# Five stacked 128-row products in place of six in a cross-attention key product

## The diff under test

The 192 channels now lie as a chunk of 128 partitions and one of 64. The small chunk with its deviation and mask rows takes partitions 0 to 95, and partitions 96 to 127 of two further arrays hold its low parts (32 rows in each), against a twin copy of the key weights' high parts. Products of five stacked arrays of 128 rows replace the six of 96 and 98 rows. The standard deviation is split into a high and a low row, spread by two transfers. The low parts of the small chunk change partitions and are computed on VectorE (`split_side`); GpSimd keeps those of the large chunk. ScalarE writes the high parts with two activations for one. The exponentials and the context sum come one step later (`SUM`), and VectorE's evacuations and one shift move by a step. In the mixer the left factors go from GpSimd to VectorE, and GpSimd does the group norm's power before the first low parts of the experts' weights.

```diff
-HALF = DC // 2
-W = HALF + 1
+CH = (P, DC - P)
+SMALL = DC - P
+HEIGHT = (P, SMALL + 1)
+TWIN = (P, SMALL + 2)
+MASK_ROW = SMALL + 2
...
-MASKED = -1e27
+MASKED = -2.0 ** 90
...
-        SUM = NG + 3
+        SUM = NG + 4
...
             def spread_sd(b):
-                sp.wait_ge(sdT_evac, b + 1)
-                sp.dma_start(ctxT[b % 2][HALF:W, 1, 0:(FULL + 1) * P].rearrange("o (t p) -> o t p", p=P), sdT[:]).then_inc(sd_in[b % 2], 16)
+                sp.wait_ge(sd_rest, b + 1)
+                for part in range(2):
+                    sp.dma_start(ctxT[b % 2][SMALL + part:SMALL + part + 1, 1, 0:(FULL + 1) * P].rearrange("o (t p) -> o t p", p=P), sd_part[:, part, :].bitcast(F32)).then_inc(sd_in[b % 2], 16)
...
             def split_rest(n):   # GpSimd
-                pool.tensor_tensor(xs_low[n % 3][:, :, 0:k], ctxT[b % 2][:, :, 256 * g:256 * g + k], xs_high[n % 3][:, :, 0:k].bitcast(F32), ALU.subtract).then_inc(xs_rest, 1)
+                v, raw = xs[n % 3], ctxT[b % 2][:, :, 256 * g:256 * g + k]
+                pool.tensor_tensor(v[:, 1, 0:k], raw[:, 0], v[:, 0, 0:k].bitcast(F32), ALU.subtract).then_inc(xs_rest, 1)
+
+            def sd_low(b):
+                pool.wait_ge(sdT_evac, b + 1)
+                pool.tensor_tensor(sd_part[:, 1, :], sdT[:], sd_part[:, 0, :].bitcast(F32), ALU.subtract).then_inc(sd_rest, 1)
...
-            gate_up_low(0)
-            gate_up_low(1)
-            down_low(0)
-
             for h in range(2):
                 pool.wait_ge(gn_var, h + 1)
...
+            gate_up_low(0)
             rstd(4)
+            gate_up_low(1)
             rstd(5)
+            down_low(0)
...
             def keys(n):   # TensorE
                 pe.wait_ge(xs_rest, n + 1)
+                pe.wait_ge(xs_side, n + 1)
...
-                    for s, (x_, w_) in enumerate(((xs_high, 0), (xs_low, 0), (xs_high, 1))):
-                        for c in range(2):
-                            d = DEPTH[c]
-                            last = mm(bank[0:rows(t), key_banks(n) + i, :], x_[n % 3][0:d, c, i * P:i * P + rows(t)],
-                                      keyq[0:d, c, w_, 0:slot + 1:slot, :], s == 0 and c == 0, s == 2 and c == 1)
+                    for s, (x_, w_) in enumerate(((0, 0), (0, 1), (2, 2), (3, 3), (1, 0))):
+                        last = mm(bank[0:rows(t), key_banks(n) + i, :], xs[n % 3][:, x_, i * P:i * P + rows(t)],
+                                  keyq[:, w_, 0:slot + 1:slot, :], s == 0, s == 4)
...
+            def twin(lo, hi):   # ScalarE
+                for j in range(2):
+                    last = A(keyq[96:P, 2 + j, lo:hi, :], keyq[32 * j:32 * j + 32, 2, lo:hi, :].bitcast(F32), ACT.Copy)
+                last.then_inc(key_twin, 1)
...
             def split_high(n):   # ScalarE
-                A(xs_high[n % 3][:, :, 0:k], ctxT[b % 2][:, :, 256 * g:256 * g + k], ACT.Copy).then_inc(xs_split, 1)
+                A(xs[n % 3][:, 0, 0:k], ctxT[b % 2][:, 0, 256 * g:256 * g + k], ACT.Copy)
+                A(xs[n % 3][0:96, 2:4, 0:k], ctxT[b % 2][0:96, 1:2, 256 * g:256 * g + k].broadcast_to([96, 2, k]), ACT.Copy).then_inc(xs_split, 1)
...
+            def split_side(n):   # VectorE
+                b, g = divmod(n, NG)
+                dve.wait_ge(xs_split, n + 1)
+                k = 256 if g < NG - 1 else TAIL
+                v, side_ = xs[n % 3], ctxT[b % 2][:, 1, 256 * g:256 * g + k]
+                for j in range(2):
+                    last = V.tensor_tensor(v[96:P, 2 + j, 0:k], side_[32 * j:32 * j + 32], v[32 * j:32 * j + 32, 2 + j, 0:k].bitcast(F32), ALU.subtract)
+                last.then_inc(xs_side, 1)
...
-                if g != 2 and 0 <= u - SHIFT < groups:
+                if g not in (2, 3) and 0 <= u - SHIFT < groups:
                     shift_scores(u - SHIFT)
                 if u < groups:
                     key_sums(u)
-                if g == 2 and 2 <= b <= B + 1:
+                if g == 3 and 2 <= b <= B + 1:
                     evac_sum(b - 2)
-                if g == 3 and 2 <= b <= B + 1:
+                if g == 4 and 2 <= b <= B + 1:
                     evac_latent_out(b - 2)
                 if g == 1 and 1 <= b <= B:
                     max_diagonal(b - 1)
-                if g == 2 and 0 <= u - SHIFT < groups:
+                if g in (2, 3) and 0 <= u - SHIFT < groups:
                     shift_scores(u - SHIFT)
+                if u + 2 < groups:
+                    split_side(u + 2)
                 if u + LEAD < groups:
                     group_stats(u + LEAD)
                 if u < groups:
                     norm_scores(u)
                     running_max(u)
...
+            def left_side(lv):   # VectorE; the same operation leaves GpSimd
+                if lv == 3:
+                    dve.wait_ge(e_act, 2 * NT)
+                left = lambda v: v.rearrange("p (n s m) -> p n s m", s=2, m=1 << lv)[:, :, 0]
+                V.tensor_tensor(left(ex[:, lv, :]), left(ex[:, lv, :]), left(rkT), ALU.mult).then_inc(left_ready, 1)
```

More of the change, by code:

```diff
@@ L106, in build @@
         headsel = sb("headsel", [P, 4])
-        keyq = sb("keyq", [P, 2, 2, 5, D], F32R)
-        split_a = keyq[:].rearrange("p a b c d -> p (a b c d)")[:, 0:12 * D].rearrange("p (a b d) -> p a b d", a=6, b=2)
+        keyq = sb("keyq", [P, 4, 5, D], F32R)
+        split_a = keyq[:].rearrange("p m s d -> p (m s d)")[:, 0:12 * D].rearrange("p (a b d) -> p a b d", a=6, b=2)
         split_b = sb("split_b", [P, 6, B * T], F32R)
-        xs_high, xs_low = ([split_b[0:ROWS, k + i].rearrange("p (c k) -> p c k", c=2) for i in range(3)] for k in (0, 3))
+        xs = [split_b[:, 2 * i:2 * i + 2].rearrange("p a (c k) -> p (a c) k", c=2) for i in range(3)]
         gu_part = [[split_a[:, 2 * i + part] for part in range(2)] for i in range(2)]
@@ L121, in build @@
         ones_row = ones[0:1, :]
-        wkv = sb("wkv", [W, 2, 2 * D])
-        lnx = sb("lnx", [HALF, 4])
-        lnx_g, lnx_b = lnx[:, 0:2], lnx[:, 2:4]
+        wkv = sb("wkv", [P, 2, 2 * D])
+        lnx = sb("lnx", [P, 6])
+        lnx_g, lnx_b = lnx[:, 0:2], lnx[:, 2:6]
         cols = sb("cols", [P, 23])
@@ L156, in build @@
         oT2 = oT
-        *ctxT, at = carve(0, *[(ROWS, 2, MROW)] * 2)
+        *ctxT, at = carve(0, *[(P, 2, MROW)] * 2)
         xh0, xh1, at = carve(at, *[(P, FULL + 1, ROW)] * 2)
@@ L177, in build @@
         sdT = sb("sdT", [FULL + 1, P])
+        sd_part = sb("sd_part", [FULL + 1, 2, P], F32R)
         kss = sb("kss", [P, 2, 2, H])
@@ L184, in build @@
         side = sb("side", [P, 1922])
-        ysb, olat, yT, diag, mbc, row_max_part, _ = carve(0, (P, NPAIR, ROW), (P, NPAIR, P), (W, 2, NPAIR, P), (P, NPAIR, P), (P, D), (P, D), of=side)
+        ysb, olat, yT, diag, mbc, row_max_part, _ = carve(0, (P, NPAIR, ROW), (P, NPAIR, P), (P, 2, NPAIR, P), (P, NPAIR, P), (P, D), (P, D), of=side)
         wt, xpb, fe, _ = carve(0, (65, B * T), (32, B * T), (P, 12, NT, NE), of=side)
@@ L322, in load_turned @@
                     sp.wait_ge(xs_rest, NG * (b - 1))
-                sp.dma_start(ctxT[b % 2][0:HALF, :, 0:S], a["p_ctxT"][b].rearrange("(c p) s -> p c s", p=HALF)).then_inc(ctxT_in[b % 2], 16)
+                    sp.wait_ge(xs_side, NG * (b - 1))
+                for c in range(2):
+                    sp.dma_start(ctxT[b % 2][0:CH[c], c, 0:S], a["p_ctxT"][b][c * P:c * P + CH[c], :]).then_inc(ctxT_in[b % 2], 16)
                 if b == 0:
                     sp.wait_ge(mask_ready, 1)
-                sp.dma_start(ctxT[b % 2][W:W + 1, 1, :].rearrange("o (p m) -> o p m", m=MPIECE),
+                sp.dma_start(ctxT[b % 2][MASK_ROW:MASK_ROW + 1, 1, :].rearrange("o (p m) -> o p m", m=MPIECE),
                              mask_flat[b * P // B:(b + 1) * P // B, :]).then_inc(ctxT_in[b % 2], 16)
             def spread_sd(b):
-                sp.wait_ge(sdT_evac, b + 1)
-                sp.dma_start(ctxT[b % 2][HALF:W, 1, 0:(FULL + 1) * P].rearrange("o (t p) -> o t p", p=P), sdT[:]).then_inc(sd_in[b % 2], 16)
+                sp.wait_ge(sd_rest, b + 1)
+                for part in range(2):
+                    sp.dma_start(ctxT[b % 2][SMALL + part:SMALL + part + 1, 1, 0:(FULL + 1) * P].rearrange("o (t p) -> o t p", p=P), sd_part[:, part, :].bitcast(F32)).then_inc(sd_in[b % 2], 16)
             for dst, src in ((ident[:], a["c_ident"]), (cols[:], a["v_cols"]), (lnx[:], a["v_lnx"])):
@@ L336, in _ @@
             sp.dma_start(X[:], x_dram).then_inc(x_in, 16)
-            sp.dma_start(wkv_raw[:], a["t_Wkv"].rearrange("(c p) n -> p c n", p=HALF)).then_inc(setup_in, 16)
+            for c in range(2):
+                sp.dma_start(wkv_raw[0:CH[c], c, :], a["t_Wkv"][c * P:c * P + CH[c], :]).then_inc(setup_in, 16)
             sp.dma_start(mask_in[:], a["p_mask"]).then_inc(mask_in_sem, 16)
@@ L389, in _ @@
             sp.wait_ge(xs_rest, groups)
+            sp.wait_ge(xs_side, groups)
             sp.wait_ge(y_mm, B - 2)
@@ L398, in _ @@
             sp.wait_ge(stored, 16 * NT)
-        SETUP = 4 * 16
```

(63 more changed lines are left out.)

36 lines of the change are left out of this document (16 added, 20 removed).

## The program it belongs to

```python
xn = layernorm(x, ln_x_g, ln_x_b)               # x: context, 8 x 1601 x 192
ln = layernorm(latents, ln_l_g, ln_l_b)         # 8 x 64 x 256
q = ln @ Wq.T
kv = concatenate([xn @ Wkv.T, ln @ Wlkv.T], axis=1)
k, v = kv[..., :256], kv[..., 256:]             # 4 heads of 64
attn = einsum('bhid,bhjd->bhij', rmsnorm(q, qn_g) * 64 ** -0.5, rmsnorm(k, kn_g))
attn = softmax(where(full_mask, attn, -max))
x = x + einsum('bhij,bhjd->bhid', attn, v) @ Wo.T + bo
x = x + recurrent_mixer(layernorm(x))           # scan over 64 steps, group norm, gate
x = x + experts(layernorm(x))                   # 16 experts, top 4, and a shared one
```

## Where the time went without the edit

| | |
|---|---|
| median of 3 | 528.2 us (527.94 to 531.03) |
| profiled execution | 528.14 us, span 526.4 us |
| PE busy | 456.7 us (87%) |
| DVE busy | 372.4 us (71%) |
| POOL busy | 269.9 us (51%) |
| ACT busy | 217.5 us (41%) |
| window 200 to 250 us: PE, DVE, ACT, POOL busy | 47.76, 40.55, 26.78, 31.98 us |
| whole chain that ended last | DVE 30%, PE 29%, POOL 25%, issue 11% |

### One profiled run, no edit

One profiled execution on the slowest core, in us unless ns is written; L12 is line 12 of the kernel. 1 busy time (PEld: TensorE's weight loads), 2 busy tenths in 40 slices (PEclk: granted clock), 3 DMA queues, 4 the chain that ended last, 5 costly groups with the idle time before them and its releaser, 6 DMA issues.

```text
span 526.4 us, 6598 instructions
## 1 busy us (share of the span) xinstructions
PE 456.7 (87%) x2146; PEld 358.0 (68%) x2146; DVE 372.4 (71%) x850; ACT 217.5 (41%) x471; POOL 269.9 (51%) x261
## 2 busy tenths in 40 slices
PE   3787787998989989989989989788899787789996
PEld 0464555876877877868778768685366665678885
DVE  5746576787887888878876775533568756887776
ACT  0236443554554545654445534231053025335551
POOL 5454868659568576595685543001372232435550
PEclk9999988799999999999999979896999899989999
DMA  7705970051231501514000000920000000000001
GB/s 237 184 1 135 249 183 2 1 140 49 59 82 49 138 9 44 140 50 96 0 2 0 2 0 7 396 108 0 1 0 1 0 0 1 0 2 2 0 2 40
DMA packets 23590, 31.74 MB, mean 60 GB/s; under 512 B 2674, under 2 KB 19268, under 8 KB 23556
## 3 DMA queue, kind: packets, MB, share of 16 engines
q1 hardware_dynamic: 23556, 31.32, 21.3%
HBM read 30.69 MB, written 0.52 MB: 59 GB/s over the span
## 4 chain that ended last, share of the span: by engine, by line
DVE 30%; PE 29%; POOL 25%; issue 11%; ACT 3%; DMA 1%; SPq 0%; DVEq 0%; POOLq 0%; ACTq 0%
PE bank L565 28%; POOL kr L469 16%; DVE kss L1368 5%; DVE arena L1380 5%; DVE arena L1416 5%; POOL crs L440 3%; POOL split_b L463 2%; DVE kguard L1371 2%; DVE arena L1576 1%; DVE arena L1562 1%; DMA mask_in<-in_p_mask 1%; POOL cve L439 1%; POOL cguard L441 1%; DVE arena L1418 1%; DVE cst L1313 1%
## 5 line engine op out<-in xcount | busy, mean ns | idle before, releaser
L565 PE MATMUL bank<-keyq,split_b 96*128 96x512 f32 (+2 forms) x828 | 198.2, 390 | 14.6 <-DVE split_b L1633 9.7
L565 PEld LDWEIGHTS bank<-keyq,split_b 96*128 96x128 f32 (+2 forms) x828 | 147.3, 196 | 47.8 <-DVE split_b L1633 11.6
L469 POOL TENSOR_TENSOR kr<-kguard,neg_half 128x8 f32<-128x8 f32 (+1 forms) x56 | 87.1, 1555 | 95.4 <-DVE kguard L1371 94.9
L565 PE MATMUL bank<-arena 128*128 128x193 f32 (+4 forms) x528 | 104.7, 343 | 11.7 <-ACT arena L1116 6.9
L565 PEld LDWEIGHTS bank<-arena 128*128 128x128 f32 (+2 forms) x528 | 89.0, 198 | 24.2 <-ACT arena L1116 11.3
L1380 DVE TENSOR_TENSOR arena<-bank,kr 128x512 f32<-128x512 f32 (+1 forms) x56 | 36.6, 653 | 58.0 <-POOL kr L469 58.0
L463 POOL TENSOR_TENSOR split_b<-arena,split_b 98x512 fp32r<-98x512 f32 (+1 forms) x56 | 65.4, 1169 | 7.5 <-ACT split_b L1092 7.5
L1116 ACT ACTIVATE arena<-arena 128x512 f32<-128x512 f32 x48 | 30.2, 631 | 75.5 <-DVE arena L1416 75.5
L1109 ACT ACTIVATE arena<-bank 128x512 f32<-128x512 f32 (+1 forms) x56 | 31.5, 563 | 51.3 <-PE bank L565 51.0
L565 PE MATMUL bank<-split_b,keyq 128*128 128x512 f32 x204 | 49.6, 393 | 0.1
L565 PEld LDWEIGHTS bank<-split_b,keyq 128*128 128x128 f32 x204 | 37.5, 190 | 7.4 <-DVE split_b L1624 0.2
(11 more groups left out here) (216 smaller groups left out, 598.7 us busy)
## 6 DMA issues: line engine op xcount, KB each, us to landing
arena<-in_p_ctxT SPq DMA_DIRECT2D x8, 1200.8 KB, 8.8
arena<-in_ctx SPq DMA_DIRECT2D x16, 576.0 KB, 4.9
arena<-in_p_experts SPq DMA_DIRECT2D x1, 2688.0 KB, 18.2
arena<-in_p_experts SPq DMA_DIRECT2D x1, 2304.0 KB, 12.5
arena<-in_p_experts SPq DMA_DIRECT2D x1, 1536.0 KB, 7.1
X<-in_x SPq DMA_DIRECT2D x1, 512.0 KB, 4.1
arena<-in_t_Wlkv SPq DMA_DIRECT2D x1, 512.0 KB, 8.9
out<-arena SPq DMA_DIRECT2D x4, 128.0 KB, 1.8
```

Of the source, the lines that this page charges most:

```text
L469: pool.tensor_tensor(kr[0:r, n % 2, 0:k], kg_[0:r, n % 2, 0:k], neg_half[0:r, 0:4 * k].rearrange("p (t h) -> p t h", h=H), ALU.pow).then_i ...
L565: return nc.tensor.matmul(out_, l, r, start=start, stop=stop, skip_group_check=shared)
```

## Measured

The edit saved 1.1% of the run time.

The changed kernel takes 523.15 us in the median of 4 runs (520.81 to 524.33), against 529.15 us (527.94 to 531.03) for the kernel before in the same comparison: a ratio of 0.9888, with a 95% interval of 0.9852 to 0.9925. It is 6 us faster. Its profiled execution took 520.81 us, at the lower end of its runs, with a span of 519.0 us.

What follows compares the result with a forecast made beforehand. A loop of VectorE and GpSimd, not TensorE, was taken to set the pace. Saving 8 us there, losing 1.5 us at the start and saving 1 us in the mixer led to 520.5 us, range 511 to 530.

Steps and rivals of the forecast that it cites:

- the account of what sets the pace: From 60 to 310 us, a loop of VectorE and GpSimd, one turn 4.57 us, paces the kernel though TensorE looks full.
- the two main terms of the sum: In the loop, per batch: GpSimd's smaller subtraction saves about 1.8 us, VectorE's two added subtractions per step cost 0.7 us.
- TensorE does not set the pace: Two of twelve products leave each step, at most 27 us over 52 full steps; little of that is on the loop.
- Relief of GpSimd: GpSimd's subtraction falls from 1.29 to about 0.7 us, no longer overlapping VectorE's running maximum: about 1.8 us per batch saved.
- VectorE's subtractions: Two of 0.37 us per step fit VectorE's 0.94 us wait, except in steps evacuating sums: 0.7 us per batch lost.
- The balance of the two: GpSimd's smaller subtraction against VectorE's added ones in the loop: net 1.1 us per batch saved, over seven batches.
- the 8 predicted: Saving in the VectorE and GpSimd loop: net 1.1 us times seven batches, 8 us.
- The start: Before the loop, a longer path (low parts of the deviations, two transfers, twin copies): 1.5 us lost.
- The mixer: GpSimd's earlier group-norm power and the left factors on VectorE: 1 us saved together.

## Afterwards

### Why the prediction was right, and where its sum was not

The prediction said 520.5 us, faster; the kernel took 523.15 us against 529.15. The direction and the size held, and so did the account of what sets the pace. But the two main terms of the sum were each too small, by 1.0 and by 2.2 us a batch, and as they stand on opposite sides the total hid it: in that it was luck.

**The main cause.** The time fell because GpSimd's subtraction per group shrank from 512 to 256 columns, and it fell by only 6 us because VectorE took over the rest. Halving GpSimd's subtraction alone, with all six products kept, took the kernel before from 528.3 to 506.5 us, 21.8 us less. Taking VectorE's new subtractions out of the changed kernel took it to 508.1 us, so that they cost it 15 us. These two are nearly the whole account. Without those subtractions the changed kernel, with all else that the change brings, is 20.2 us faster than the kernel before, and the halved subtraction alone gives 21.8; the removed product, the new schedule, the longer start and the mixer together thus add nothing to it in these runs.

**TensorE does not set the pace: right.** The prediction held that little of the 27 us of removed products lies on the loop. Removing one product of six alone, and nothing else, gave 527.2 against 528.3 us. A batch stayed at 35.5 us, and VectorE's wait for GpSimd's power from 60 to 310 us stayed at 48.7 us against 48.9. A lower clock did not eat the gain: in a batch at full clock in both traces, TensorE's busy time fell from 33.3 to 31.5 us and the batch stayed at 35.37. A TensorE that is busy 95% of a window (47.76 of 50 us) was still not what the loop waited for. The exception is a short one: at half clock near 312 us of the kernel before, twelve products took 5.09 us for 3.12, and the step waited for them.

**Relief of GpSimd, put at 1.8 us a batch: too small.** This was the first mis-sized term. Halving the subtraction alone shortened the batch from 35.5 to 32.65 us, 2.8 us. The mechanism was the one named: the running maximum on VectorE fell from 952 to 693 ns, and the chain of the context scales on GpSimd started earlier. But the count was wrong. I took 0.3 us on four steps and 0.6 on one; six of the seven steps gained, between 0.34 and 0.66 us. I missed that the other half of the context scales makes a second step wait for GpSimd. The lines of before, the maximum (L1395) alone and then beside GpSimd's subtraction (L463):

```profile
207.30 0.69 DVE L1395 TENSOR_TENSOR arena<-arena 128x512 f32<-128x512 f32 x1
...
211.07 1.29 POOL L463 TENSOR_TENSOR split_b<-arena,split_b 98x512 fp32r<-98x512 f32 x1
...
211.86 1.05 DVE L1395 TENSOR_TENSOR arena<-arena 128x512 f32<-128x512 f32 x1
```

The Trainium skill, "SBUF — State Buffer", section "SBUF: two separate sides", says that VectorE with two SBUF inputs and a GpSimd instruction that reads SBUF exclude each other. The trace agrees: the maximum, with two such inputs, took 1.05 us beside the 98x512 subtraction and 0.69 us alone, and the normalisation, which reads PSUM, kept 0.69 us beside it.

**VectorE's subtractions, charged with 0.7 us a batch: far too small.** This was the second mis-sized term. Without them a batch took 32.30 us, with them 35.19, so they cost 2.9 us. The charge was meant for the steps that evacuate sums; that step alone lost 1.03 us, since it also does the shift and the subtractions ahead of the next normalisation, so that VectorE came 1.5 us after the power had ended. The rest was missing. In the step that starts with the 65-row group's power, the power to hide behind is short, 1.00 us, and beside the pair of subtractions both slow down, the power to 1.23 us and the pair to 1.28: 0.94 us went into the turn. Four of the other five steps, which were to absorb the pair at no cost, lost 0.23 to 0.32 us each; only one absorbed it. The pair takes 0.85 us there, not 0.74, and the power beside it grows from 1.64 to 1.87 us (its mean was 1772 ns with them and 1663 without).

**The move between partitions** is part of this cost and was not in the prediction. With two subtractions of the same size that stay on partitions 0 to 31, the kernel took 518.5 us. The move is thus worth 3.4 to 4.6 of the 15 us (by the ratios to before and by the medians). The other 10 to 12 us go with the subtractions themselves and were not divided further.

**The balance of the two** was predicted at 1.1 us a batch. The traces of before and after show 0.3 us in the middle batches, and 2.4 us in the first six together. What saved the total is outside them, and no term of the sum foresaw it: the last two batches gave 4.6 us. Part of that is a step of the profiled execution of before that TensorE at half clock stretched to 7.15 us; with five products and nothing else changed, these two batches were 2.0 us shorter. So the loop gave 7.0 us in the two profiled executions, close to the 8 predicted, mostly by luck. The median gain of the whole kernel is 6 us rather than the 7.4 us between the two profiled spans.

**The schedule** (exponentials and context sum one step later, evacuations moved) got no term in the sum, and it should have had one. With it undone the changed kernel takes 527.9 us, no better than before. The loop over VectorE and GpSimd takes 270 us from its first power to its last with either schedule, so the 5 us lie elsewhere. In the profiled executions the span behind the loop is 7 us longer with the old schedule, and TensorE spends about 37 us of it at half clock, against 17 with the new; from 345 to 365 us the granted clock was 0.66 and 1.00. Whether the clock is all of it, and why it differs, stays open. Undoing only the sum's step gives 555.9 us, since TensorE then waits some 4.8 us a batch for VectorE's evacuation.

**The start, put at 1.5 us lost: right.** The first power began at 50.80 us before and at 52.69 after, and at 52.98 to 53.59 in three variants of the changed kernel: 1.9 to 2.8 us lost. **The mixer, put at 1 us saved:** not shown. From the end of the 72 products ahead of it to the first product after it, the stretch of left factors, right factors and picks took 15.26 us before (396.69 to 411.95) and 17.15 after (387.68 to 404.83) in the chain of waits, 1.9 us longer as a whole with the left factors on VectorE. What the earlier group-norm power gave is not separated from the clock around it, and no run tried it alone.

### What to carry to other kernels

Find the loop that paces a stage by what each engine waited for, not by the busiest engine: here 27 us of work left an engine that was 95% busy, and 1 us came back, which is within the noise. When work moves to an engine that waits in that loop, count the wait step by step, and count what the work does to its partner's instructions; a mean wait hides the steps that have none. Two changes of program order that guard one buffer are first tried together: undoing one of two cost 33 us here, undoing both cost 5.

### What the runs showed of the hardware

- GpSimd's power on 128x8 elements took 1.64 us by itself and up to 1.87 us, in some turns 1.93, when VectorE's two-input subtractions ran beside it; with the subtractions out, its mean returned to 1663 ns. The slowing goes both ways: beside a power on 65x4 elements (1.23 us, 1.00 by itself) two VectorE subtractions took 1.28 us, not 0.85.
- A float32 subtraction of 256 columns took 0.42 us on VectorE in the median on 32 partitions, and 0.41 on 97; one of 65 columns on 32 partitions took 0.22. Here the columns set the time and the partitions did not.
- Two VectorE instructions on the same starting partitions overlapped by about 0.08 us; around one that reads or writes other starting partitions they did not.
- Executions of one kernel tend to spread with TensorE's mean granted clock: 524.2 us at 0.951 and 530.2 us at 0.929, with exceptions in between. With one product of six left out the ten executions had mean clocks of 0.922 to 0.942, against 0.951 to 0.967 with all six in the same comparison.
